# A graph layer's first loads in another order, with the first pair loaded ahead of the loop

## The diff under test

- `dst_units` and `dst_tiles` are loaded on ScalarE's queue; `dst_units` is padded to 128 partitions. On the sync engine's queue x follows the projection weights directly.
- The memset of `sums_v` is cut into 12 pieces. The memset of `sums_1` moves ahead of the work on `dst_units`.
- ScalarE runs one small activation early. The matmul that spreads the units' counts stands after 16 instead of 12 projections.
- The first pair's edges and indices are loaded ahead of the loop. In the loop the sync engine loads the following pair's, and after the last pair a pair of zeros. The loads of x beside the sums are issued after the loop, and so after the waits of that last round.

```diff
             load_weights(0)
-            load_x(0)
-            load_x(1)
-            sp.dma_start(dst_units[:, :], dst_units_d).then_inc(s_dstu, 16)
-            load_x(2)
-            load_x(3)
+            for k in range(len(X_SPLIT) - 1):
+                load_x(k)
             load_weights(1)
-            sp.dma_start(dst_tiles[:, :], dst_tiles_d).then_inc(s_dstt, 16)
+            for half in range(len(HALVES)):
+                load_edges(half, 0)
+            for q in range(len(INDEX_COLS)):
+                load_index(q, 0)
+            sp.dma_start(attr[:, 0:PAIR_ATTR], attr_d[:, 0:PAIR_ATTR]).then_inc(s_attr, 16)
             load_weights(2)
-            sp.dma_start(attr[:, 0:PAIR_ATTR], attr_d[:, 0:PAIR_ATTR]).then_inc(s_attr, 16)
...
-                    with sp.Fori(0, n):
-                        it = counted(sp, reg)
-                        for half, (a, b) in enumerate(HALVES):
+                    with sp.Fori(0, n) as j:
+                        it = sp.snap(reg, min_val=1, max_val=pairs * max_passes)
+                        sp.reg_alu(next_pair, v + (j + 1) // n, pairs, ALU.min)
+                        following = sp.snap(next_pair, min_val=0, max_val=pairs)
+                        for half in range(len(HALVES)):
                             sp.wait_ge(s_hid_mm, it * 2 + (half + 1))
-                            sp.dma_start(edges[:, a:b],
+                            load_edges(half, following)
...
                             sp.wait_ge(s_prod, it * NG + 2 * (q + 1))
-                            sp.dma_start(index[q][:, :],
+                            load_index(q, following)
...
                     c = bass.ds((v + 1) * PAIR_ATTR, PAIR_ATTR)
                     sp.wait_ge(s_attr, v * 16 + 16)
                     sp.dma_start(attr[:, c], attr_d[:, c]).then_inc(s_attr, 16)
-                it = counted(sp, reg)
-                for half, (a, b) in enumerate(HALVES):
-                    sp.wait_ge(s_hid_mm, it * 2 + (half + 1))
-                    sp.dma_start(edges[:, a:b], edges_d[pairs - 1, :, a:b]).then_inc(s_edges[half], 16)
...
-            pool.memset(sums_v[0:3 * V_CH, :], 0.0).then_inc(s_zeroed, 1)
+            for i in range(12):
+                pool.memset(sums_v[0:3 * V_CH, i * NN // 2:(i + 1) * NN // 2], 0.0).then_inc(s_zeroed, 1)
...
             act.dma_start(node_attr[:, :], node_d).then_inc(s_nodes, 16)
+            act.dma_start(dst_units[:, :], dst_units_d).then_inc(s_dstu, 16)
+            act.dma_start(dst_tiles[:, :], dst_tiles_d).then_inc(s_dstt, 16)
+            act.wait_ge(s_ones, 1)
+            nc.scalar.activation(warm[:, :], ones[:, 0:1], ACT.Copy)
...
-            UNIT_ROWS_AFTER = node_tiles // 2
+            UNIT_ROWS_AFTER = 2 * node_tiles // 3
```

More of the change, by code:

```diff
@@ L86, in build @@
     NN = node_tiles * P
-    n_units = dst_units_d.shape[0]
-    pairs = n_units // 2
+    pairs = src_d.shape[0] - 1
+    n_units = 2 * pairs
+    assert n_units <= P
     last_base = NN - WINDOW
@@ L102, in build @@
     dst_tiles = sb("dst_tiles", [P, pairs * SLOTS], I32)
-    dst_units = sb("dst_units", [n_units, UNIT], I32)
+    dst_units = sb("dst_units", [P, UNIT], I32)
     edges = sb("edges", [P, UNIT])
@@ L110, in build @@
     sums_v = sb("sums_v", [P, 6 * NN])
[L112 to L116, removed]
+    lo = sb("lo", [P, 1])
+    hi = sb("hi", [P, 1])
+    span = sb("span", [P, 1], I32)
+    span_windows = sb("span_windows", [P, 1], I32)
+    passes = sb("passes", [P, 1])
     diag = sb("diag", [n_units, 2 * n_units])
@@ L150, in build @@
     eps = sb("eps", [P, 1])
+    warm = sb("warm", [P, 1])
     gate_sb = small[:, 0:2 * O_S].rearrange("p (s c) -> p s c", s=2)
@@ L261, in load_x, with load_edges @@
                 sp.dma_start(xb[3 * V_CH:P, a:b], xb_d[:, a:b]).then_inc(s_x[k], 16)
-            load_weights(0)
-            load_x(0)
-            load_x(1)
-            sp.dma_start(dst_units[:, :], dst_units_d).then_inc(s_dstu, 16)
-            load_x(2)
-            load_x(3)
-            load_weights(1)
-            sp.dma_start(dst_tiles[:, :], dst_tiles_d).then_inc(s_dstt, 16)
+            def load_edges(half, pair):
+                a, b = HALVES[half]
+                sp.dma_start(edges[:, a:b], edges_d[bass.ds(pair, 1), :, a:b].rearrange("a p n -> (a p) n"))\
+                  .then_inc(s_edges[half], 16)
@@ new lines, in load_index @@
+            def load_index(q, pair):
+                a, b = INDEX_COLS[q]
+                sp.dma_start(index[q][:, :], src_d[bass.ds(pair, 1), :, a:b].rearrange("a p n -> (a p) n"))\
+                  .then_inc(s_index[q], 16)
+            load_weights(0)
+            for k in range(len(X_SPLIT) - 1):
+                load_x(k)
+            load_weights(1)
+            for half in range(len(HALVES)):
+                load_edges(half, 0)
+            for q in range(len(INDEX_COLS)):
+                load_index(q, 0)
@@ L271, in _ @@
+            sp.dma_start(attr[:, 0:PAIR_ATTR], attr_d[:, 0:PAIR_ATTR]).then_inc(s_attr, 16)
             load_weights(2)
-            sp.dma_start(attr[:, 0:PAIR_ATTR], attr_d[:, 0:PAIR_ATTR]).then_inc(s_attr, 16)
             sp.wait_ge(s_ctl, 1)
-            with sp.register("sync_iteration") as reg:
-                sp.reg_mov(reg, 0)
+            with sp.register("sync_iteration") as reg, sp.register("following_pair") as next_pair:
+                sp.reg_mov(reg, 1)
                 with sp.Fori(0, pairs) as v:
@@ L283, in _ @@
                             sp.wait_ge(s_hid_mm, it * 2 + (half + 1))
-                            sp.dma_start(edges[:, a:b],
-                                         edges_d[bass.ds(v, 1), :, a:b].rearrange("a p n -> (a p) n"))\
-                              .then_inc(s_edges[half], 16)
-                        for q, (a, b) in enumerate(INDEX_COLS):
+                            load_edges(half, following)
+                        for q in range(len(INDEX_COLS)):
                             sp.wait_ge(s_prod, it * NG + 2 * (q + 1))
-                            sp.dma_start(index[q][:, :],
-                                         src_d[bass.ds(v, 1), :, a:b].rearrange("a p n -> (a p) n"))\
-                              .then_inc(s_index[q], 16)
+                            load_index(q, following)
@@ L299, in _ @@
                     sp.dma_start(attr[:, c], attr_d[:, c]).then_inc(s_attr, 16)
-                it = counted(sp, reg)
-                for half, (a, b) in enumerate(HALVES):
-                    sp.wait_ge(s_hid_mm, it * 2 + (half + 1))
-                    sp.dma_start(edges[:, a:b], edges_d[pairs - 1, :, a:b]).then_inc(s_edges[half], 16)
+                it = sp.snap(reg, min_val=1, max_val=pairs * max_passes + 1)
                 sp.dma_start(sums_1[S_CH:P, :], xa_d[0:S_CH, :]).then_inc(s_xsum, 16)
@@ L308, in _ @@
                     sp.dma_start(sums_v[3 * V_CH:P, 2 * i * NN:(2 * i + 1) * NN], v_i).then_inc(s_xsum, 16)
-                sp.wait_ge(s_prod, it * NG + NG)
+                sp.wait_ge(s_prod, it * NG)
                 sp.dma_start(y_all[:, 0:Y_FIRST, :], x_d[0:Y_FIRST * P, :].rearrange("(i p) c -> p i c", p=P))\
                   .then_inc(s_xr[0], 16)
-                sp.wait_ge(s_agg, it * NG + NG)
+                sp.wait_ge(s_agg, it * NG)
             full = node_tiles - 1
@@ L448, in _ @@
             scale((3 * V_CH, P), C_PB, P, 1 / math.sqrt(V_CH)).then_inc(s_lin1, 1)
+            nc.vector.memset(sums_1[0:S_CH, :], 0.0).then_inc(s_zeroed, 1)
             dve.wait_ge(s_dstu, 16)
@@ L459, in _ @@
             eye = ident[0:n_units, 0:n_units]
-            nc.vector.tensor_scalar(diag[:, 0:n_units], eye, lo[:, 0:1], None, ALU.mult)
-            nc.vector.tensor_scalar(diag[:, n_units:], eye, passes[:, 0:1], None, ALU.mult).then_inc(s_diag, 1)
+            nc.vector.tensor_scalar(diag[:, 0:n_units], eye, lo[0:n_units, 0:1], None, ALU.mult)
+            nc.vector.tensor_scalar(diag[:, n_units:], eye, passes[0:n_units, 0:1], None, ALU.mult).then_inc(s_diag, 1)
             dve.wait_ge(s_rows, 1)
@@ L503, in _ @@
             last.then_inc(s_out_w, 1)
-            nc.vector.memset(sums_1[0:S_CH, :], 0.0).then_inc(s_zeroed, 1)
             dve.wait_ge(s_h_mm, node_tiles)
@@ L594, in add_sums @@
                 add(sums_v, 2 * V_CH, 2 * V_CH, V_CH, 4, 1, 2, P + k0 + WINDOW, 2 * P).then_inc(s_added, 1)
-            dve.wait_ge(s_zeroed, 2)
+            dve.wait_ge(s_zeroed, 13)
             with dve.register("vector_iteration") as reg, dve.register("window_a") as window_a, \
@@ L848 @@
         .reshape(pairs, 2 * HID, UNIT)
+    edges = np.concatenate([edges, np.zeros((1,) + edges.shape[1:], edges.dtype)])
+    dst_u = np.full((P, UNIT), n, dst_p.dtype)
+    dst_u[:2 * pairs] = dst_p.reshape(pairs * 2, UNIT)
     vectors = x[:, S_CH:].reshape(n, V_CH, 3).transpose(2, 1, 0)
@@ L884 @@
         place(4 + i, 2 * V_CH, OUT_V[CROSS[5 - 2 * i][3]], l2v[S_CH + V_CH:])
-    arrays = {"xa": xa, "xb": xb, "x": x, "src": src_t, "dst_tiles": dst_t,
```

(3 more changed lines are left out.)

## What the kernel has to compute

```python
h_s = s @ lin1_ws * a * _inv(S_IN)
h_v = jnp.einsum('nci,cd->ndi', v, lin1_wv) * a[:, :, None] * _inv(V_IN)
w = silu(edge_scalars @ fc_w1 * _inv(R)) @ fc_w2 * _inv(FC_HID)
es, ev = h_s[edge_src], h_v[edge_src]
# products of w, es, ev and the four edge attributes: mid_s, mid_v
agg = segment_sum(mid, edge_dst) / sqrt(16)
pre = self_connection(x) + agg @ lin2        # scalars and vectors
out = layernorm(x + gated(pre))
```

## Baseline

| what | value |
|---|---|
| time, median of 3 | 1131.69 us (1130.79 to 1131.99) |
| profiled execution, its own time | 1132.75 us |
| its span | 1131.0 us |
| TensorE busy | 1050.4 us (93%) |
| VectorE busy | 841.7 us (74%) |
| GpSimd busy | 810.6 us (72%), of it 773.4 us in 812 gathers |
| GpSimd idle before gathers | 259.9 us, of it 232.8 us "issue" |
| loads of the first 15.75 us | 32 to 295 GB/s in slices of 2.25 us |
| an index load, issue to landing | 1.6 us |

### Profiler output for the unedited kernel

How to read it: one execution, slowest core, us unless ns; L and a number is a source line. 1 busy time by engine, 2 the same in 40 slices (tenths; PEclk the granted TensorE clock), 3 DMA queues, 4 the chain that set the end, 5 groups by cost and what they waited for, 6 DMA issues and landing times.

```text
span 1131.0 us, 21896 instructions
## 1 busy us (share of the span) xinstructions
PE 1050.4 (93%) x4432; PEld 572.4 (51%) x4432; DVE 841.7 (74%) x2469; ACT 153.0 (14%) x296; POOL 810.6 (72%) x843
## 2 busy tenths in 40 slices
PE   6799999999999999999999999999999999999694
PEld 6454554545544545445454454544545445454394
DVE  4677777777877778787787777877777777776475
ACT  3201111110111101111111111111110111111022
POOL 6677777777777777777777777777777777777223
PEclk8999999999999999999999999999999999999898
DMA  6433333343433333334343343333433333334602
GB/s 181 110 100 99 84 99 85 97 102 82 101 89 94 99 84 99 96 87 102 82 102 99 84 100 84 99 101 82 102 83 101 99 84 99 85 98 104 162 2 71
DMA packets 109310, 107.68 MB, mean 95 GB/s; under 512 B 57334, under 2 KB 87584, under 8 KB 109140
## 3 DMA queue, kind: packets, MB, share of 16 engines
q0 software_dynamic: 38976, 66.57, 24.6%
q1 hardware_dynamic: 66932, 38.93, 13.1%
q10 hardware_dynamic: 3392, 2.06, 0.6%
HBM read 103.44 MB, written 4.05 MB: 95 GB/s over the span
## 4 chain that ended last, share of the span: by engine, by line
POOL 33%; issue 33%; DMA 16%; DVE 7%; PE 4%; POOLq 3%; DVEq 2%; SPq 0%; ACT 0%
POOL arena L359 33%; DMA arena<-h_table,index 14%; DVE arena L536 3%; PE bank L809 3%; DMA index<-src_dram 1%; DVE selector L566 1%; POOLq L227 1%; DVE sums_v L581 1%; DMA dst_units<-dst_units_dram 1%; DVE arena L527 1%; POOL arena L247 1%; DVEq L581 1%; DVEq L608 1%; POOLq L354 1%; PE bank L744 1%
## 5 line engine op out<-in xcount | busy, mean ns | idle before, releaser
L359 POOL DMA_INDIRECT arena<-h_table,index x812 | 773.4, 953 | 259.9 <-issue 232.8
L744 PE MATMUL bank<-arena,selector 128*128 128x416 f32 x1624 | 636.7, 526 | 47.7 <-DVE arena L536 47.5
L744 PEld LDWEIGHTS bank<-arena,selector 128*128 128x128 f32 x1624 | 290.8, 191 | 301.3 <-issue 165.7
L536 DVE TENSOR_TENSOR arena<-bank,arena 128x288 f32<-128x288 f32 x812 | 334.8, 448 | 0.0
L527 DVE TENSOR_TENSOR arena<-bank,arena 128x256 f32<-128x256 f32 x464 | 181.2, 390 | 164.7 <-DMA arena<-h_table,index 157.2
L728 PE MATMUL bank<-weights,hidden 64*128 64x224 f32 x1632 | 217.2, 379 | 2.5 <-DVE arena L536 2.5
L728 PEld LDWEIGHTS bank<-weights,hidden 64*128 64x128 f32 x1632 | 136.5, 186 | 150.5 <-issue 112.4
L391 ACT ACTIVATE hidden<-bank 128x512 f32<-128x512 f32 x118 | 64.1, 544 | 621.9 <-PE bank L718 621.9
L581 DVE TENSOR_TENSOR sums_v<-bank,sums_v 64x96 f32 x590 | 139.6, 252 | 6.4
L566 DVE TENSOR_TENSOR selector<-arena,attr 128x1024 f32<-128x1024 f32 x116 | 126.2, 1088 | 19.8 <-PE bank L744 18.5
L718 PE MATMUL bank<-edges,weights 128*128 128x512 f32 x236 | 116.3, 574 | 2.0 <-ACT hidden L391 2.0
(11 more groups left out here) (57 smaller groups left out, 188.4 us busy)
## 6 DMA issues: line engine op xcount, KB each, us to landing
edges<-edges_dram SPq DMA_DIRECT2D x59, 256.0 KB
arena<-h_table,index POOLq DMA_INDIRECT x812, 2.6
edges<-edges_dram SPq DMA_DIRECT2D x59, 192.0 KB, 2.7
index<-src_dram SPq DMA_DIRECT2D x174, 2.0 KB, 1.6
attr<-attr_dram SPq DMA_DIRECT2D x59, 28.0 KB
arena<-x_dram SPq DMA_DIRECT2D x1, 1120.0 KB, 5.6
index<-src_dram SPq DMA_DIRECT2D x58, 1.0 KB
h_table<-arena ACTq DMA_DIRECT2D x1, 880.0 KB, 5.0
```

Of the source, the lines that this page charges most:

```text
L359: pool.indirect_dma_start(out=gathered[:, j, :], out_offset=None, in_=table, in_offset=bass.IndirectOffsetOnAxis(ap=index[g // 2][:, col:c ...
L536: last = nc.vector.tensor_tensor(products[:, g, k, 2 * S_CH:].rearrange("p (i a c) -> p i a c", i=3, a=3), kinds, ev, ALU.mult)
L744: last = nc.tensor.matmul(sums_ps[ab][:, 0:PROD], selector[:, j * P:(j + 1) * P], products[:, g, k, :], start=(t == 0), stop=(t == TILES - 1))
```

## A guess before measuring

GpSimd's gathers were taken to set the loop's pace, so only the start and end counted: 1131.7 - 10 - 3 = about 1118 us, range 1108 to 1127.

## On the chip

Run time went up by 3.8%.

The changed kernel takes 1176.57 us (1176.05 to 1177.28) where the kernel before took 1131.84 us in the same comparison. The ratio is 1.0381, with a 95% interval of 1.0364 to 1.0399: slower by 3.8%, outside the range that was forecast, and close to the time given for the strongest way to the other side.

A forecast was written before the change was run, and what follows sets the result against it.

The forecast's parts named there:

- the strongest way to the other side: Loop: the attributes' 1.1 us delay lengthens each of 57 later pairs, costing 63 us, ending near 1181 us; chance slower 0.08.
- The gathers set the loop's pace: Loop: once it runs, GpSimd's gathers set the pace, so only time before the first and after the last is summed.
- that the late attributes would be absorbed: Loop: attributes land about 1.1 us after the selector's former start; over 2 us vector engine idling per pair absorbs this.
- The start: Before the first gather: shorter waits on loads, projections and memset bring it from 33.38 to about 23 us, 10 us gained.
- The end: After the last gather: x's 2 MB lands before the output matmuls, at about 1069 us against 1072.31, 3 us gained.

## Afterwards

### Why the prediction was wrong

**The main cause.** The change asks for each pair's edge attributes after that pair's indices instead of one pair ahead. The first selector product now stands waiting for them: in a pair in the middle of the loop the vector engine is idle for 1.66 us ahead of it, where it was idle for 0.33 us before. Undoing this alone brings the changed kernel from 1176.57 to 1132.36 us, and doing it alone to the kernel before makes that 1176.32 us. What the wait costs is not its own length. It shifts the vector engine so that the second selector product of nearly every pair begins 0.12 to 0.18 us ahead of a gather, and while it runs the gather on GpSimd does not get on: it takes 1.63 us in place of 0.95. The gathers set the loop's pace, and their busy time grew by 44.4 us, which is the loop's growth of 44.55 us. With a useless instruction put ahead of the second selector, which moves it by 0.33 us, and the attributes as late as ever, the kernel took 1135.61 us.

The Trainium skill, "SBUF — State Buffer", in the section "Who interferes with whom", says that a vector instruction with two SBUF inputs contends with a GpSimd instruction that reads SBUF. The selector product reads the one-hot rows and the attributes from SBUF, and the gather reads its indices there, so the trace agrees; and 336 gathers of the changed kernel that began under vector instructions with at most one SBUF input were not lengthened. The page adds as an inference that descriptor generation, which needs the write side, is not held up by such products. Here gathers whose descriptors GpSimd makes were held up by 0.70 us, and the measurement decides. Which access of the gather is the blocked one was not tested.

**The step that failed: that the late attributes would be absorbed.** The prediction saw the wait and sized the selector's delay at 1.1 us (the idle time ahead of it grew from 0.33 to 1.66 us, by 1.33 us, in that pair, and by 1.40 us in the mean of the 57 later pairs). It held that the vector engine's idle time of over 2 us a pair would take it up, with a slower kernel at 1181 us as the strongest way to the other side, given 8 chances in 100. The idle time can take it up: with the useless instruction added, the same wait and 0.41 us more work a pair left the time within 0.3% of the kernel before. Nor did GpSimd wait longer for slots or indices in the changed kernel (257.6 us of idle time ahead of the gathers against 259.9). What the step left out is that GpSimd and the vector engine disturb each other, so that *when* a product runs matters and not only whether there is slack. The rival came near the time, but its mechanism, 1.1 us handed on through each pair, is not what happened; a pair grew by 0.78 us (44.55 / 57), for the most part from one longer gather. About 35 of the 44.4 us stand in the gathers under the second selector and 6.5 in those under the first, of which 15 took 1.26 to 1.43 us. That the forecast of this rival lay near the time is luck.

**The start: 10 us forecast, 2.05 us measured.** That the unit destinations' load was a long wait and would shrink was right (11.72 to 4.8 us), and it was also read rightly that the memset holds the diagonals. But the sum then let the cut memset give way to them. It did not: they waited 10.73 us, to the memset's end at 21.03 us, and the projections behind them waited too, so that the last table store was issued at 27.94 us. With the memset held back until the diagonals were made they took 0.28 us each and that store was issued at 19.75 us. The Trainium skill, "SBUF — State Buffer", in the section "Who interferes with whom", has `tensor_scalar` able to enter a mode that takes the port pair shared with GpSimd, where whoever issues first blocks the other for that whole instruction. That the diagonals were held agrees (10.73 against 0.28 us). So do seven scalings of weights, also `tensor_scalar`, which met pieces of the memset when it was held back: they took 1.31 to 1.61 us each and ended just behind the end of a piece. That the diagonals were held past seven ends of memset pieces goes further, and there the measurement decides.

**The end: 3 us gain forecast, 0.8 us loss measured.** It was right that x's loads had delayed the last gathers: the last product came 11.6 us after the last gather before, and 4.9 us after it now. Moving 2 MB behind that product was sized too low, though. TensorE waited 10.23 us for them, and the output matmuls began 19.0 us after the last gather instead of 19.3. The residual's rows queued behind them landed in 13.1 us and not 5.6, and the first vector step of the tail came 23.0 us after the last gather against 22.8.

**What held.** The gathers set the loop's pace. Without the attributes' lateness the rest of the change was measured at a ratio of 0.9982 (0.9968 to 0.9996): about 2 us, where the two terms above had promised 13.

### What to carry to other kernels

When a load moves, look at every load that stands behind it in the same instruction stream: here the indices were moved ahead by a pair, and the attributes, which nobody meant to move, slid back by one. Before you count a new wait as absorbed by slack, look at what the shifted engine shares with the one that sets the pace, and compare the durations of the pacing instruction and not only its waits; a fixed schedule can repeat one bad coincidence round after round, here in 56 of 58. Cutting a long write that blocks another engine into pieces is no sure remedy: one awaited instruction got in at none of seven boundaries, others at the next one each. Put the short, awaited instruction ahead of the write: the diagonals, made before the memset began, took 0.28 us each in place of 10.73.

### What the runs showed of the hardware

- A gather that begins while the vector engine multiplies two SBUF operands is held until about 0.14 us before the product's recorded end, and then takes its 0.95 us. One that begins before the product, or up to 0.04 us after its start, is not lengthened; from 0.05 us after it on, it is. Under vector instructions with at most one SBUF input 336 gathers of the changed kernel took 0.94 to 0.96 us.
- Inert work that moved one product by 0.33 us made the changed kernel faster by 41 us (1176.57 to 1135.61 us, a ratio to the kernel before of 1.0381 and then 1.0012).
- Memsets of 1.4 us one after another on GpSimd kept a `tensor_scalar` of the vector engine, 0.28 us long by itself, waiting for about 10.4 us; at none of the seven boundaries between them did it get in. Seven other `tensor_scalar`s, 0.21 to 0.39 us long by themselves, met the same memsets in another run and took 1.31 to 1.61 us, each until 0.08 to 0.25 us after the end of one memset. Why the two differ was not tested.
